# Weaving a group's final steps into the next part, double-buffering split pieces, and moving sums over 768 rows off TensorE

**Profile.** The page is one execution under the profiler, slowest core; times in us unless marked ns, Lnnn a source line. Parts: engine busy times, 40 slices in busy tenths (PEclk is TensorE's granted clock), DMA queues, the critical chain, the costliest instruction groups (busy, mean ns, idle before and its releaser), DMA issues.

```text
span 1960.1 us, 39866 instructions
## 1 busy us (share of the span) xinstructions
PE 1661.3 (85%) x14852; PEld 1169.8 (60%) x14852; DVE 1050.2 (54%) x2041; ACT 977.2 (50%) x2084; POOL 473.4 (24%) x506
## 2 busy tenths in 40 slices
PE   6979998899979899898997575699889957998693
PEld 6637653467534675445753444588767855877672
DVE  4448643676535774456832266475257765776201
ACT  3468545685356763467732121365345634655341
POOL 0101100011000210001100111445543444454854
PEclk9979998999989999898998675699889977999797
DMA  6410262101631006400065600011120261001312
GB/s 218 135 33 2 66 209 79 37 2 43 207 105 37 2 10 206 137 25 13 2 180 153 171 1 16 17 34 38 50 53 18 72 185 37 22 18 42 84 38 59
DMA packets 78955, 139.99 MB, mean 71 GB/s; under 512 B 10824, under 2 KB 46096, under 8 KB 78512
## 3 DMA queue, kind: packets, MB, share of 16 engines
q1 hardware_dynamic: 70896, 120.56, 20.7%
q0 software_dynamic: 6912, 14.16, 3.2%
q10 hardware_dynamic: 960, 2.69, 0.5%
HBM read 105.82 MB, written 31.56 MB: 70 GB/s over the span
## 4 chain that ended last, share of the span: by engine, by line
PE 53%; DVE 11%; issue 11%; DMA 10%; ACT 8%; POOL 4%; SPq 3%; POOLq 0%; ACTq 0%; DVEq 0%
PE bank L1876 7%; PE psum_s L1888 5%; DMA stage<-w 5%; PE bank L1595 4%; PE psum_s L1605 4%; DMA stage<-b 3%; PE psum_o L1789 3%; PE psum_s L1637 2%; PE psum_o L1697 2%; DVE stage L1070 2%; PE psum_o L1656 2%; PE psum_s L1729 2%; POOL yg L795 2%; PE psum_o L1778 2%; PE bank L1671 2%
## 5 line engine op out<-in xcount | busy, mean ns | idle before, releaser
L1876 PE MATMUL bank<-xb,experts 96*128 96x128 f16 (+1 forms) x2880 | 219.5, 227 | 1.6 <-ACT arrival L1052 1.1
L782 POOL TENSOR_TENSOR arrival<-arrival 128x384 f16<-128x384 f32 x160 | 150.6, 949 | 263.6 <-ACT arrival L1052 263.0
L1876 PEld LDWEIGHTS bank<-xb,experts 96*128 (+3 forms) x2880 | 189.2, 100 | 27.9 <-issue 9.9
L1888 PE MATMUL psum_s<-experts,arrival 128*128 (+1 forms) x1440 | 142.0, 255 | 10.2 <-POOL arrival L782 8.0
L1581 PE MATMUL bank<-feat,wf_high 128*128 128x400 f16 x576 | 144.6, 333 | 0.0
L1581 PE MATMUL psum_s<-feat,wf_high 128*128 128x400 f16 x576 | 144.5, 332 | 0.0
L1188 DVE RECIPROCAL rec<-denb 128x200 f32<-128x200 f32 x96 | 133.7, 1393 | 12.1 <-ACT denb L899 12.1
L726 POOL TENSOR_TENSOR scor<-scor,rec 128x200 f32<-128x200 f32 x96 | 58.5, 610 | 334.5 <-DVE rec L1188 334.5
L816 ACT ACTIVATE stage<-stage 97x768 f16<-97x768 f32 (+1 forms) x64 | 48.6, 759 | 175.4 <-DMA stage<-w 110.5
L1888 PEld LDWEIGHTS psum_s<-experts,arrival 128*128 128x128 f16 x1440 | 119.7, 101 | 26.2 <-issue 14.8
L1050 ACT ACTIVATE arrival<-bank 128x384 f16<-128x384 f32 x160 | 79.0, 494 | 106.1 <-PE bank L1876 82.9
(11 more groups left out here) (266 smaller groups left out, 3866.6 us busy)
## 6 DMA issues: line engine op xcount, KB each, us to landing
wf_new<-wf SPq DMA_DIRECT2D x96, 384.0 KB, 4.2
stage<-w SPq DMA_DIRECT2D x64, 288.0 KB
split_w<-stage SPq DMA_DIRECT2D x64, 288.0 KB
experts<-split_w SPq DMA_DIRECT2D x32, 576.0 KB
sorted_y<-arrival SPq DMA_DIRECT2D x80, 96.0 KB
patch_t<-patches SPq DMA_DIRECT2D x16, 384.0 KB, 4.0
token_x<-rows_or_spots SPq DMA_DIRECT2D x8, 384.0 KB, 2.6
feat<-wqT ACTq DMA_DIRECT2D x2, 1152.0 KB, 14.8
```

The source lines that it names most:

```text
L782: pool.tensor_tensor(he[B % 2][1][:, 3 * j:3 * j + 3, :], geluf[j].rearrange("p (m n) -> p m n", n=128), he[B % 2][0][:, 3 * j:3 * j + 3, ...
L1876: last = pe.matmul(PB[j][:, 128 * m:128 * m + 128], experts[0:FC + k, weight_cols(B, at, 128)], xb[B % 2][0:FC + k, KC * x + k, :], start= ...
L1888: last = pe.matmul(PB[2][:, 0:D], he[B % 2][x][:, m, :], experts[:, weight_cols(B, at, D)], start=(m == 0 and r == 0), stop=(m == FM - 1 a ...
```

**Timings so far.**

| | before |
|---|---|
| median of three runs | 1960.8 us (1959.88 to 1964.26) |
| profiled execution, its own time | 1962.0 us |
| span of the profiled execution | 1960.1 us |
| TensorE (PE) busy | 1661.3 us, 85% |
| VectorE (DVE) busy | 1050.2 us, 54% |
| ScalarE (ACT) busy | 977.2 us, 50% |
| GpSimd (POOL) busy | 473.4 us, 24% |
| mean granted TensorE clock, of full speed | 0.906 |

**Task.**

```python
def _L0_attn_ref(x, Wk, Wv, Wq, Wt, bt, gt, betat, Wf, bf, gf, betaf, Wo, bo):
    ...
    out = out.transpose(1, 3, 0, 2, 4).reshape(b, n, G * INNER)     # 3072 wide
    fused = gelu(_ln(out @ Wf + bf, gf, betaf), approximate=False)  # 768 wide
    return fused @ Wo + bo

h = _L0_tok_ref(x, ...)
h = h + _L0_attn_ref(_layernorm(h, axis=-1), ...)
h = h + _L0_ffn_ref(_layernorm(h, axis=-1), ...)   # attention, then 8 experts, 2 of them per token
h = h + _L1_attn_ref(_layernorm(h, axis=-1), ...)  # causal attention
h = h + _L1_ffn_ref(_layernorm(h, axis=-1), ...)   # attention, then 8 experts, 2 of them per token
```

**Change tried.** Three things are changed. (1) The tail of the last group becomes a fifth stream, T, of the late part; the late part's loads and fills begin during the last group's product with `Wf`, and some buffers are laid out anew so that the two parts can overlap. (2) `stage` gets two buffers, each with its own semaphore; loads go out two pieces ahead; five pieces instead of four are done in the query steps. `stage16` keeps one. (3) For the normalization over 768 rows, GpSimd adds the six slices of `y768` as they come, and VectorE sums the six slices of `ysq`; TensorE makes one product of each sum instead of six.

```diff
-FIRST_EXPERTS = 4
+FIRST_EXPERTS = 5
+LATE_AT = 6
...
-        stage = sb("stage", [128, KC * FF // 2], lin)
+        stage = sb("stage", [128, 2, KC * FF // 2], lin)
...
-        STAGE_AT = [2, 9, 20, 21]
+        STAGE_AT = [1, 4, 8, 20, 23]
...
-            return EARLY_STAGES + p // 2 if p % 2 else None
+            return EARLY_STAGES + p // 2 if p % 2 and EARLY_STAGES + p // 2 < STAGES else None
...
+        def closing():
+            return [("mean",), ("center",), ("square",), ("sums",), ("var",), ("std",), ("rec",), ("scale",)] \
+                + [("gelu", m) for m in range(WM)] + [("last", t) for t in range(GT)]
...
-            G=[step for u in range(2 * GROUPS) for step in combine(u)])
+            G=[step for u in range(2 * GROUPS) for step in combine(u)],
+            T=closing())
         MERGE = dict(
-            pe=("FFFFSSFFFSFSSSSSSSSSFFSSSFSFSSSS
+            pe=("TFFFTFSFSFFFSFSSSSSSSSSSTTFSFSSSSSFSFSTT
...
-            act=("FFFFSFSFSSSSFFFSSFSSFFFF
+            act=("FTFFTFSFSFSSSTTTTTTSFFSSFSFSFFFF
...
-            dve=("FFFFFFFSFSSSFSFSSSSSSFSFSSFSFSFSSSFSSSFFFF
+            dve=("FFFTTFFFFSFSTSSFSFSSSSSTSSFSFSSFSFSSSFSSTTFSFFTT
...
             def lin_sp(i, tail, front):
                 for s in range(EARLY_STAGES):
                     stage_store(i, s)
-                    stage_load(i, s + 1)
+                    stage_load(i, s + 2)
                 for p in range(PIECES):
...
+                    if not front and p >= LATE_AT and p - LATE_AT < LATE_LOADS:
+                        late_load(p - LATE_AT)
                     if stage_slot(p) is not None:
                         s = stage_slot(p)
                         stage_store(i, s)
-                        if s + 1 < STAGES:
-                            stage_load(i, s + 1)
+                        if s + 2 < STAGES:
+                            stage_load(i, s + 2)
...
+                for m in range(1, WM):
+                    pool.wait_ge(wf_free, i * WM + m + 1 + 2)
+                    if m >= 2:
+                        pool.wait_ge(ysum_done, i * (WM - 1) + m - 1)
+                    pool.tensor_tensor(ysum, y768[:, 0, :] if m == 1 else ysum, y768[:, m, :], ALU.add).then_inc(ysum_done, 1)
...
+                if c == TAIL["sums"]:
+                    dve.wait_ge(ysq_done, i + 1)
+                    dve.tensor_reduce(sqsum, ysq.rearrange("p m t -> p t m"), AX.X, ALU.add).then_inc(norm_step_done, 1)
...
                 if s == TAIL["mean"]:
-                    pe.wait_ge(wf_free, i * WM + WM + 2)
-                    for m in range(WM):
-                        last = pe.matmul(PB[5][:, 0:TOK], mean768[:, :], y768[:, m, :], start=(m == 0), stop=(m == WM - 1))
-                    last.then_inc(mean_ready, 1)
+                    pe.wait_ge(ysum_done, i * (WM - 1) + WM - 1)
+                    pe.matmul(PB[sums][:, 0:TOK], mean768[:, :], ysum, start=True, stop=True).then_inc(mean_ready, 1)
                 if s == TAIL["var"]:
-                    pe.wait_ge(ysq_done, i + 1)
-                    for m in range(WM):
-                        last = pe.matmul(PB[5][:, 0:TOK], mean768[:, :], ysq[:, m, :], start=(m == 0), stop=(m == WM - 1))
-                    last.then_inc(yvar_ready, 1)
+                    pe.wait_ge(norm_step_done, norm_count(i, "sums"))
+                    pe.matmul(PB[sums][:, 0:TOK], mean768[:, :], sqsum, start=True, stop=True).then_inc(yvar_ready, 1)
...
-            pe.wait_ge(hid_done, TILES)
             pe.wait_ge(late_in, 16 * LATE_LOADS)
```

More of the change, by code:

```diff
@@ L129, in build @@
         lin = ExitStack()
+        QC = CHUNKS // QUARTERS
         patch_t = sb("patch_t", [128, GT, PK, 128], lin)
+        upos = sb("upos", [128, 2, LG, TOK], lin)
+        uneg = sb("uneg", [128, 2, LG, TOK], lin)
+        scor = sb("scor", [128, 3, 2 * QQ], lin)
+        rec = sb("rec", [128, TOK], lin)
+        wo = sb("wo_sb", [128, WM, D], lin)
+        bob = sb("bob", [128, D], lin)
+        mean768 = sb("mean768_sb", [128, 128], lin)
+        fcol = sb("fcol", [128, 3, WM], lin)
+        feat = sb("feat", [128, CHUNKS, TOK], lin)
+        stage = sb("stage", [128, 2, KC * FF // 2], lin)
+        stage16 = sb("stage16", [128, 2, KC * FF // 2], lin, F16)
+        wf_new = sb("wf_new", [128, SLOTS, QC, 128], lin)
+        wf16 = [sb(f"wf_{part}", [128, SLOTS, QC, 128], lin, F16) for part in ("high", "low")]
         conv_w = sb("conv_w_sb", [128, PK, D], lin)
         posb = sb("posb", [128, D], lin)
-        feat = sb("feat", [128, CHUNKS, TOK], lin)
-        QC = CHUNKS // QUARTERS
         wqt = [sb(f"wqt_{part}", [FC, KC, CHUNKS, 128], lin, F16) for part in ("high", "low")]
-        wf_new = sb("wf_new", [128, SLOTS, QC, 128], lin)
-        wf16 = [sb(f"wf_{part}", [128, SLOTS, QC, 128], lin, F16) for part in ("high", "low")]
         kpos = sb("kpos", [128, GI, 2, PITCH], lin)
         kneg = sb("kneg", [128, GI, 2, PITCH], lin)
-        upos = sb("upos", [128, 2, LG, TOK], lin)
-        uneg = sb("uneg", [128, 2, LG, TOK], lin)
         vblk_or_sq = sb("vblk_or_sq", [128, 2 * TOK], lin)
-        scor = sb("scor", [128, 3, 2 * QQ], lin)
         denb = sb("denb", [128, 2, TOK], lin)
-        rec = sb("rec", [128, TOK], lin)
         gq = sb("gq", [128, 2, TOK], lin)
@@ L189, in build @@
         late = ExitStack()
+        experts = sb("experts", [128, E * EXPERT], late, F16)
+        arrival = [sb(f"arrival{a}", [128, KC * FF], late) for a in range(2)]
+        kexp = sb("kexp", [FC, H, TOK], late)
+        xTa = sb("xTa", [FC, KC, PAD], late)
         xres = sb("xres", [128, RES_GROUPS * GT, D], late)
         mxn = sb("mxn", [128, GT, D], late)
-        experts = sb("experts", [128, E * EXPERT], late, F16)
-        arrival = [sb(f"arrival{a}", [128, KC * FF], late) for a in range(2)]
         qk_b = sb("qk_b", [FC, 2, KC], late)
@@ L315, in build @@
         a2_in = sem("a2_in")
-        stage_in, stage_high, stage_low, stage_out = map(sem, ("stage_in", "stage_high", "stage_low", "stage_out"))
+        stage_in = [sem(f"stage_in{a}") for a in range(2)]
+        stage_high, stage_low, stage_out = map(sem, ("stage_high", "stage_low", "stage_out"))
         expert_in = [sem(f"expert_in{e}") for e in range(E)]
@@ L392, in build, with norm_count @@
         HALVES = ((0, 0), (0, 1), (1, 0))
-        TAIL = dict(mean=2, center=3, square=5, var=9, std=10, rec=11, scale=12, gelu=14, out=20)
+        NORM_STEPS = dict(center=1, sums=2, rec=3, scale=4)
+        def norm_count(i, step):
+            return i * len(NORM_STEPS) + NORM_STEPS[step]
+        TAIL = dict(mean=2, center=3, square=5, sums=6, var=9, std=10, rec=11, scale=12, gelu=14, out=20)
         LATE_OUT = 2
@@ L433, in lin_passes @@
             body(GROUPS - 1, True, False)
-        def last_tail(tail):
-            for c in range(CHUNKS):
-                tail(GROUPS - 1, c)
-        STAGE_AT = [2, 9, 20, 21]
+        LAST_SUMS, LAST_OUT = 3, 0
+        STAGE_AT = [1, 4, 8, 20, 23]
         EARLY_STAGES = len(STAGE_AT)
         def stage_slot(p):
-            return EARLY_STAGES + p // 2 if p % 2 else None
+            return EARLY_STAGES + p // 2 if p % 2 and EARLY_STAGES + p // 2 < STAGES else None
         def stage_piece(s):
@@ new lines, in build @@
+            act=("FTFFTFSFSFSSSTTTTTTSFFSSFSFSFFFFBBFBBFBBBFBBBBBBFSBBBBFBBSBSFSBBBSBBBBBBBBSFBBFBBBBSBBSBBBSBFBBSFBBBBBBBBBBFBB"
+                   "BFBBBBBFBBBBBBFBBBBBBBBBBBBBBBBBBBBBBBBBBBBFFBBBFBBBBBBBBBSFBBBBBSFBSSFSBBBBBFSBFBBBSFSBBBBSBBSBBBBBFSBFBBBSFS"
+                   "BBBBSBSBBBBBBBSBBFFBBBBSBFBSFBSSFFFFBFBBFBBBFBBBBBBBBSFBBBBBSFBSSFSBBBBBBBFSFBBBBSFSBBBSBSBBBBBSFBBBBBFBSSFSBB"
+                   "SBBBBBBSFFBBBBBSBFBSBBSBSFBBBBBBBBBFFBBBBFBFBBBBBBBBBBBBBBBBBBBBBBBBBBBBBBBBBBBBBBBBBBBBBBBBBBBBBBBBBBBBBBBBBB"
+                   "BBBBBBBBBBBBBBBB"),
@@ new lines, in build @@
+            dve=("FFFTTFFFFSFSTSSFSFSSSSSTSSFSFSSFSFSSSFSSTTFSFFTTFFFFFFFFFFFFFSFSSSSFSSSSSFSFSFSSSFSSFSSSSFSFFFFFFFFFGGGGFFFGFG"
+                   "FGGSFFSFSSSSSFSSFSSFFSFSSSFSFSSSSSSFFSFSSSFSFSSSSSSFSFSSFSFSFSSSFSSGSFGFGGFGFGFGFFGFFFFFFFSFSFSSSSSFSSFSSFFSFS"
+                   "SSFSFSSSSSSFFSFSSSSFSSSSFSSFSFSSFSFSSSSSSFFSFFFFFFFFGGGGGGGGGGGGGGGG"),
+            pool=("FFFFFFFFBBFBBBFBBBBBBFFBBBBBBBBBBBBBFBBFBBBBBBBBBBBBBFBBBBFBBBBBBBBBBBBBBBBBBBBBGGBBBGGBBBBBBFFBBBBGGBGGBBBBBB"
+                    "FBBFBBBBBBFBFBBBBBBBBBBBFFBBBBBBBBFBBBFBBBBBGGGFGFGGGGBBFFBBBBBBBBBBBBFFBBBBBBBBFBFBBBBBBBBBFFBBBBBBBBBBFBFBBB"
+                    "BBBBBBFBBFBBBBBBGGBBGGBBBBBBGBBBGBBBGBBGBBBBBBBBBBBBBBBBBBBBBBBBBBBBBBBBBBBBBBBBBBBBGGGGGGGG"),
@@ L544, in build @@
+            sp=("FFFFFBBFBBBBBFBBBBBBFBBBBBBBBBBFBBBFBBBFBBBFBBBBBBBBBBFBBBBBBFFBBFBBBFBBBBFBBBBBFBBBFBBBGBBBBGBBBBBBBBBBBBBBBB"
+                  "GG"),
         )
@@ L613, in stage_store, with late_load @@
                                  stage16[FC:FC + 1, :, 0:size]).then_inc(stage_out, 16)
+            def late_load(k):
+                if k == 0:
```

(129 more changed lines are left out.)

65 lines of the change are left out of this document (23 added, 42 removed).

**Effect.** The kernel now needs 4.9% less time.

The change took 1868.4 us (median of four runs, 1861.6 to 1873.0), beside 1962.5 us for the kernel before: a ratio of 0.951, with a 95% interval from 0.948 to 0.955. That is 94 us less, where 78 were predicted. The profiled execution's span is 1865.3 us (before 1960.1). Run once more, the change took 1875.7 us (0.958, 0.955 to 0.961), so a difference under about 10 us between kernels that were not measured side by side is not settled by times alone.

What follows compares the result with a forecast made beforehand. Three places, each with its own limit: the ring of split pieces, sums on the chain, idle time after the last group. 24 + 18 + 36 = 78 us off 1960.8 gives 1882.8; predicted 1882 us, range 1854 to 1918.

Steps and rivals of the forecast that it cites:

- the buffers: Last product of a group: two buffers take the load out of the ring, saving 6 us in each of four groups, 24 us.
- the sums: Next group's first part: one product of six saves 7.6 us, less VectorE's delay; 6 us for each of three groups, 18 us.
- the weaving: After the last group: attention's start moves up to about 1061 us, final steps go into idle time; 36 us counted.
- 9 idle microseconds: Last product of a group (978 to 1061 us): TensorE busy 73.9 of 83 us, the rest set by the ring.
- the store's landing: In the ring, since the half-precision buffer stays single, it replaces the load; 6 of 9 idle us per group go.
- the ring: Split pieces in a group's last product: a load starts only after the piece before was split; loads 6.5 us apart.
- the 2.66 us of a subtraction: Next group's first part: VectorE's reduction covers as many elements as this subtraction and partly delays its copies for TensorE.
- 14 us back: After the last group: final steps stand in order among dependent steps on VectorE and ScalarE, so 14 us are given back.
- The way to slower: Attention waits for woven steps, store slows ring 1 us a piece: 78 us lost, 15 added, 1975 us; slower chance 0.04.

**Why the prediction was right in its direction and sum, and wrong in its terms.**

The change made the kernel 94 us faster, 1868.4 for 1962.5 us (1875.7 us in a second run). The main cause is the second buffer for the split pieces of the experts' weights, with their loads two pieces ahead. With the loads one ahead again, everything else kept, the kernel took 1918.0 us, 42 to 50 us more than the change; with two ahead and the pieces at the same places, measured beside it, 1871.9 us, so this part is worth some 46 us. The sums moved off TensorE and the woven end, each undone alone, cost 0.5 to 8 and 4 to 12 us of the whole. If these add up, 25 to 39 us are left to what was not undone by itself: the late part's new order, its earlier loads and fills, its buffers laid out anew. The forecast of 1882 us was the sum of 24 us for the buffers, 18 for the sums and 36 for the weaving.

- **The buffers, 24 us forecast, some 46 measured: the term that was mis-sized.** The forecast put 9 idle microseconds of each group inside the product with `Wf`, and counted 6 of them on the ground that the store's landing would take the load's place in the ring of load, split and store. Both steps failed. The stretch that was read (978 to 1061 us) ends 9 us behind the product: the product itself took 74.9 us with either ring in the first three groups and 74.0 in the last, TensorE busy throughout. The ring ran past its end: ScalarE, in its fixed order, waited 4.37 and 3.78 us for two more loads, and the next group's first gelu waited behind them, which held up TensorE for 8.05 us (8.11 and 8.29 in the two groups ahead of it). With two buffers ScalarE's waits for loads are gone at these places, not cut by two thirds, and TensorE's are 1.25 to 2.18 us; with the loads one ahead again they were 8.54 to 9.06 us. Not counted at all were a second wait for a load at query step 21 of every group (4.07 to 4.79 us) and the clock: after the wait TensorE's granted clock was 0.73 over 12 us, between its levels of 1.2 and 2.4 GHz, where it is 1.00 in the change.
- **The sums, 18 us forecast: the mechanism right, the size somewhat large.** Two times six products (4.88 and 4.23 us) became two products (0.67 and 0.87 us). VectorE's reduction was put at the 2.66 us of a subtraction; it took 4.20 and is on the chain. With the six products put back, the kernel took 13 to 17 us longer from the first product with `Wf` to the end of the last, but the whole kernel took 1876.2 us, only 0.5 to 8 us more than the change. Where the rest went after that point stays open.
- **The weaving, 36 us forecast: the lead right, the loss in another place.** The gap from the last product with `Wf` to the late part's first product fell from 59.1 to 12.2 us. About 6 us of these 47 belong to the ring. With the final steps put ahead of the late part on every engine the gap was 43.5 us, so weaving alone gives 31 us there; the other 9 were not told apart. The forecast gave 14 us back to the fixed order of VectorE and ScalarE, and that step failed too. The stretch up to the first expert product grew by 16.7 us for another reason: the store of the first group's rows stood in the DMA-issuing engine's order behind the wait for the last group's end, which weaving had put beside the late part's first steps, and behind five experts' loads. It took 16.0 us to land, and ScalarE waited 37.5 us for it. With this one store issued first the stretch was 138.7 us (153.3 and 163.0 in the change's two runs, 136.6 before) and the kernel took 1857.2 us, 18.5 less than the change beside it. So weaving as it stands is worth about 4 to 12 us of the whole; with the store first it is some 23 us by the times (1880.1 with the final steps ahead), measured on two chips.
- **Not in the sum: the rest of the late part**, from the first expert product to the end, was 13.5 us shorter (712.5 to 699.0 us). Its order of steps was written anew, and all kernels with the new order took 693 to 703 us there. The old order was not tried with the other parts, and all these kernels share the new buffers and the order in which the experts are loaded as well, so that it is the order of steps is argued, not shown.
- **The way to slower**, a ring made slower by the store, did not come about: with two buffers ScalarE waits for TensorE at the end of the product with `Wf`, no longer for a load. Its price of some 15 us is about what the 16 pieces of one group make at 1 us each, and there are four groups.

That the total came out near was luck in good part: the buffers gave about twice their term, the weaving a third of its own or less, and what was not in the sum made up the difference.

**What to carry to other kernels.**

A side job with a round trip of its own (load, split, store) can cost nothing while it runs and still set the end: look at what its engine has in its order right behind it, in the next stage. And when steps are woven together, every queue that waits for a milestone moves with that milestone: look in the issuing engines for transfers that stand behind the wait without needing it.

**What the runs showed of the hardware.**

- A store of 384 KB issued right behind five experts' loads (each two transfers of 576 KB and a small one) took 16.0 us to land, and 19.5 us in the second run of the change; the median of these stores is 2.6 us. The place in the order decides, and not which store it is: with the first group's store moved ahead of the loads it took 2.6 us, and the second group's, now right behind them, 15.0. The Trainium skill, "DMA: Bandwidth & Descriptors", section "Queues, rings and completion order", says that on each DMA engine the descriptors of an issuing engine's ring are consumed in ring order; the trace fits that, with 16.0 us behind the loads and 2.6 ahead of them.
- A sum of six slices on VectorE, each output element reading values 1600 bytes apart, took 4.20 us for 2400 elements in a partition; the subtraction and the scaling over as many elements in order took 2.65. The Trainium skill, "SBUF — State Buffer", section "Door 1: The DMA port swizzle", says that reads which leave a 16-byte line each time pay a penalty; the two durations fit that, but no run changed the stride alone.
- The same twelve instructions of the mean took 4.03 us at a granted clock of 1.00 (in the kernel with the six products put back), and in the kernel before 4.88 us soon after TensorE had waited 8.1 us (granted clock 0.73) and 7.11 right after it had waited 9.2 us (granted clock 0.61): here a wait ahead of a stretch also lengthened the stretch.
